# Router of a macaron block: bias in the exponential, top six before the division, shared products moved

## The edit

- The negated largest logit goes into the exponential as a per-token bias, and ScalarE reads the logits from PSUM, one instruction per chunk.
- The six largest are found among the exponentials, not among the softmax; the unused two places of the list stand ahead of the eight that `max` writes, so they are filled earlier. Sum and reciprocal come after the dense weights are handed over.
- The gathered values are read from PSUM, and the division by the sum is done behind the gather, in the addition of the mask and in the weights of the groups.
- The product with the second reciprocal and its spread to three copies are one instruction per half and chunk, and each half is handed over by itself.
- Of the shared expert's products, the up half of the second block stands behind the transpose, and the whole third block behind the gather.

```diff
@@ -499,7 +498,8 @@
             nc.gpsimd.memset(anti_wide[:, :], 0.0).then_inc(S["consts"], 1)
             nc.gpsimd.iota(pid[:, 0:1].bitcast(i32), pattern=[[0, 1]], base=0,
                            channel_multiplier=1).then_inc(S["pid"], 1)
-            nc.gpsimd.memset(sco[:, :, NE:NE + 2], -1.0).then_inc(S["pads_made"], 1)
+            nc.gpsimd.memset(lgt[:, :, NE:NE + 2], -1.0).then_inc(S["pads_made"], 1)
+            nc.gpsimd.memset(top8[:, :, 0:8 - TOPK], -1.0).then_inc(S["pads_made"], 1)
             pool.wait_ge(S["consts"], 6)
             nc.gpsimd.affine_select(out=ident[:, :], in_=ident[:, :], compare_op=ALU.not_equal, fill=1.0,
                                     base=0, pattern=[[-1, P]], channel_multiplier=1).then_inc(S["consts"], 1)
@@ -655,7 +655,9 @@
                 c0, c1 = chunks[0], chunks[-1] + 1
                 cols = slice(c0 * P, c1 * P)
                 act.wait_ge(S["rt_shift"], q + 1)
-                nc.scalar.activation(lgt[:, c0:c1, 0:NE], lgt[:, c0:c1, 0:NE], ACT.Exp).then_inc(S["rt_exp"], 1)
+                for n in chunks:
+                    nc.scalar.activation(lgt[:, n, 0:NE], pb[6][:, n * NE:(n + 1) * NE], ACT.Exp,
+                                         bias=mx[:, n:n + 1]).then_inc(S["rt_exp"], 1)
                 if q == 0:
                     for i in range(2):
                         split_routes(q, i)
@@ -999,7 +1001,7 @@
                 link(V.tensor_tensor(inv_f, inv_f, neg_f, ALU.add))
                 link(V.tensor_scalar(inv_f, inv_f, 0.0, float(NE - 1), ALU.max, ALU.min))
                 V.tensor_scalar(onehot[:, :], inv_f, pid_f, None, ALU.is_equal).then_inc(S["onehot_made"], 1)
-                dve.wait_ge(S["pads_made"], 1)
+                dve.wait_ge(S["pads_made"], 2)
 
             def ffn(q):
                 chunks, steps, at = PASS_CHUNKS[q], PASS_STEPS[q], FIRST_STEP[q]
@@ -1015,25 +1017,23 @@
                 if q == 0:
                     one_hot()
                 else:
-                    link(V.memset(sco[:, :, NE:NE + 2], -1.0))
+                    V.memset(top8[:, :, 0:8 - TOPK], -1.0)
+                    link(V.memset(lgt[:, :, NE:NE + 2], -1.0))
 
                 dve.wait_ge(S["rt_logits"], q + 1)
                 lg = pb[6][:, c0 * NE:c1 * NE].rearrange("p (n e) -> p n e", n=nc_)
-                link(V.reduce_max(mx[:, c], lg, AX.X))
-                V.tensor_tensor(lgt[:, c, 0:NE], lg, over(mx, NE), ALU.subtract).then_inc(S["rt_shift"], 1)
-                dve.wait_ge(S["rt_exp"], q + 1)
+                V.reduce_max(mx[:, c], lg, AX.X, negate=True).then_inc(S["rt_shift"], 1)
+
+                for j, n in enumerate(chunks):
+                    dve.wait_ge(S["rt_exp"], CHUNKS * q + j + 1)
+                    last = V.max(top8[:, n, 8 - TOPK:], lgt[:, n, 0:NE])
+                link(last)
+                for n in chunks:
+                    last = V.match_replace(sco[:, n, :], top8[:, n, 0:8], lgt[:, n, :], 0.0)
+                link(last)
+                V.tensor_tensor(wd[:, c], lgt[:, c, 0:NE], sco[:, c, 0:NE], ALU.subtract).then_inc(S["rt_wd"], 1)
                 link(V.reduce_sum(sm[:, c], lgt[:, c, 0:NE], AX.X))
                 link(V.reciprocal(sm[:, c], sm[:, c]))
-                link(V.tensor_tensor(sco[:, c, 0:NE], lgt[:, c, 0:NE], over(sm, NE), ALU.mult))
-
-                for n in chunks:
-                    last = V.max(top8[:, n, :], sco[:, n, 0:NE])
-                link(last)
-                link(V.memset(top8[:, :, TOPK:8], -1.0))
-                for n in chunks:
-                    last = V.match_replace(lgt[:, n, :], top8[:, n, :], sco[:, n, :], 0.0)
-                link(last)
-                V.tensor_tensor(wd[:, c], sco[:, c, 0:NE], lgt[:, c, 0:NE], ALU.subtract).then_inc(S["rt_wd"], 1)
 
                 V.memset(h2_both[64:P], 0.0).then_inc(S["rows_cleared"], 1)
 
@@ -1047,24 +1047,32 @@
                                     scale[64:P, 384:640], ALU.mult).then_inc(S["scaled"], 1)
 
                 dve.wait_ge(S["rt_flat"], q + 1)
-                fl, so = flat[:, c0 * F:c1 * F], soft[:, c0 * F:c1 * F]
+                fl = pb[7][:, W:W + nc_ * NE].rearrange("p (a k) -> p a k", k=K8)
+                so, of = soft[:, c0 * F:c1 * F], lambda v, j: v[:, j * F:(j + 1) * F]
                 su, mk_ = sums[:, c0 * F:c1 * F], mk[:, c0 * F:c1 * F]
                 mkb = mk_.unsqueeze(2).broadcast_to([P, nc_ * F, K8])
-                link(V.tensor_copy(fl, pb[7][:, W:W + nc_ * NE].rearrange("p (a k) -> p a k", k=K8)))
-                V.reduce_sum(su, fl, AX.X)
                 link(V.tensor_scalar(so, fl, 0.0, -1e9, ALU.is_equal, ALU.mult))
-                link(V.tensor_tensor(so, so, fl, ALU.add))
+                for j, n in enumerate(chunks):
+                    last = V.scalar_tensor_tensor(out=of(so, j), in0=of(fl, j), scalar=sm[:, n:n + 1], in1=of(so, j),
+                                                  op0=ALU.mult, op1=ALU.add)
+                link(last)
                 link(V.reduce_max(mk_, so, AX.X))
                 V.tensor_tensor(so, so, mkb, ALU.subtract).then_inc(S["rt_mshift"], 1)
-                V.tensor_scalar(half_scal[:, :, c].rearrange("p f n -> p n f"),
-                                su.rearrange("p (n f) -> p n f", n=nc_), 0.5, None, ALU.mult)
+                link(V.reduce_sum(su, fl, AX.X))
+                for j, n in enumerate(chunks):
+                    V.tensor_scalar(half_scal[:, :, n], of(su, j), sm[:, n:n + 1], 0.5, ALU.mult, ALU.mult)
                 dve.wait_ge(S["rt_mexp"], q + 1)
                 link(V.reduce_sum(mk_, so, AX.X))
                 link(V.reciprocal(mk_, mk_))
-                link(V.tensor_tensor(so, so, mkb, ALU.mult))
-                a0, a1 = c0 * NE // GR, c1 * NE // GR
-                V.tensor_copy(soft3[:, a0:a1], so.rearrange("p (a f) k -> p a (f k)", a=a1 - a0).unsqueeze(2)
-                              .broadcast_to([P, a1 - a0, 3, GR])).then_inc(S["rt_soft"], 1)
+
+                for a in range(NE // GR):
+                    for j, n in enumerate(chunks):
+                        fs = slice(j * F + a * GR // K8, j * F + (a + 1) * GR // K8)
+                        last = V.tensor_tensor(
+                            soft3[:, n * (NE // GR) + a].rearrange("p r (f k) -> p r f k", k=K8),
+                            so[:, fs].unsqueeze(1).broadcast_to([P, 3, GR // K8, K8]),
+                            mkb[:, fs].unsqueeze(1).broadcast_to([P, 3, GR // K8, K8]), ALU.mult)
+                    last.then_inc(S["rt_soft"], 1)
                 if q == 0:
                     scale_weights(0)
                 low = slice(2 * GR, 3 * GR)
@@ -1449,12 +1457,12 @@
 
                 if q == 0:
                     pe.wait_ge(S["shared_gu_in"], 16)
-                for m in range(SHT - 1):
-                    shared(m)
+                shared(0)
+                shared(1, [0])
 
                 pe.wait_ge(S["rt_wd"], q + 1)
                 turned(wd, S["rt_wdt_tr"])
-                shared(SHT - 1, [0])
+                shared(1, [1])
                 pe.wait_ge(S["rt_wdt"], q + 1)
                 if q == 0:
                     pe.wait_ge(S["onehot_made"], 1)
@@ -1462,10 +1470,10 @@
                     last = MM(pb[7][:, W + (n - c0) * NE:W + (n - c0 + 1) * NE], wdT[:, n * P:(n + 1) * P], onehot[:, :],
                               start=True, stop=True)
                 last.then_inc(S["rt_flat"], 1)
-                shared(SHT - 1, [1])
+                shared(SHT - 1)
                 warm(WARM_ROUTER, 6)
-                pe.wait_ge(S["rt_soft"], q + 1)
                 for a in range(NE // GR):
+                    pe.wait_ge(S["rt_soft"], 2 * q + a + 1)
                     for n in chunks:
                         last = nc.tensor.transpose(pb[6 + a][0:3 * GR, (n - c0) * P:(n - c0 + 1) * P],
                                                    soft3[:, n * (NE // GR) + a, :, :].rearrange("p r k -> p (r k)"), ident[:, :])
```

More of the change, by code:

```diff
@@ L298, in macaron_kernel @@
         sums, mk = carve(CHUNKS * F), carve(CHUNKS * F)
-        top8 = carve(CHUNKS, 8)
+        top8 = carve(CHUNKS, 16 - TOPK)
         half_scal = carve(F, CHUNKS)
         wd = carve(CHUNKS, NE)
-        flat = carve(CHUNKS * F, K8)
         soft = carve(CHUNKS * F, K8)
```

## The computation

```python
def _moe_forward(hidden_states, gate_weight, inv_mapping, ...):
    scores = jax.nn.softmax(x @ gate_weight.T, axis=-1)
    topk_w, topk_idx = jax.lax.top_k(scores, TOPK)
    w_dense = jnp.zeros((T, E), x.dtype).at[jnp.arange(T)[:, None], topk_idx].add(topk_w)
    flat = w_dense[:, inv_mapping]
    scalar = flat.sum(-1)
    soft = jax.nn.softmax(jnp.where(flat == 0, -1000000000.0, flat), axis=-1)
    ...
    outs = jax.vmap(expert, ...)(mask_up_W, gate_W, ..., soft)
    y = jnp.einsum('fth,tf->th', outs, scalar).reshape(b, s, h)
    sh = jax.nn.silu(hidden_states @ sh_gate_W.T) * (hidden_states @ sh_up_W.T) @ sh_down_W.T
    return y + sh

x = x + 0.5 * _L0_ffn_ref(_layernorm(x), ...)
x = x + _L0_attn_ref(_layernorm(x), ...)
x = x + 0.5 * _L0_ffn_ref(_layernorm(x), ...)
```

## Baseline

| | |
|---|---|
| time of three runs | 386.36 us median, 385.94 to 389.23 |
| the profiled execution's own time | 389.24 us |
| its span, slowest core (2) | 387.5 us; the eight cores 382.0 to 387.5 us |
| granted TensorE clock, core 2 | 0.978 of full speed |
| TensorE busy | 352.3 us, 91% |
| VectorE busy | 253.7 us, 65% |
| ScalarE busy | 185.3 us, 48% |
| GpSimd busy | 153.7 us, 40% |
| chain that ended last | PE 61%, ACT 13%, DVE 11%, DMA 5%, issue 4% |

### One profiled run, no edit

How to read it: one execution, slowest core, us unless ns; L and a number is a source line. 1 busy time by engine, 2 the same in 40 slices (tenths; PEclk the granted TensorE clock), 3 DMA queues, 4 the chain that set the end, 5 groups by cost and what they waited for, 6 DMA issues and landing times.

```text
span 387.5 us, 6525 instructions; the slowest of 8 cores (382.0 to 387.5 us)
## 1 busy us (share of the span) xinstructions
PE 352.3 (91%) x2205; PEld 310.5 (80%) x2205; DVE 253.7 (65%) x698; ACT 185.3 (48%) x389; POOL 153.7 (40%) x286
## 2 busy tenths in 40 slices
PE   6979999998988878899999999899988999979996
PEld 5767888887976767778888789796877977879995
DVE  4465454435788797966999687996766653463653
ACT  2241221112596557675678666695644845232110
POOL 8501121000031965628757359583297660002200
PEclk9889999999999998989999999999999999998999
DMA  6999985000050100403003130000300695000000
GB/s 152 235 327 318 333 293 159 31 0 0 3 188 2 29 0 2 163 3 81 2 1 104 62 109 1 2 3 0 98 13 0 189 326 146 3 0 2 2 0 14
DMA packets 13679, 32.87 MB, mean 85 GB/s; under 512 B 3408, under 2 KB 7248, under 8 KB 12112
## 3 DMA queue, kind: packets, MB, share of 16 engines
q1 hardware_dynamic: 13648, 32.47, 27.6%
HBM read 32.34 MB, written 0.13 MB: 84 GB/s over the span
## 4 chain that ended last, share of the span: by engine, by line
PE 61%; ACT 13%; DVE 11%; DMA 5%; issue 4%; SPq 3%; POOL 2%; ACTq 0%; POOLq 0%; DVEq 0%
PE pb L1719 8%; PE pb L1518 8%; PE pb L1608 7%; PE pb L1636 5%; DMA arena<-expert_w 5%; PE pb L1520 4%; PE pb L1623 3%; PE pb L1544 2%; PE pb L1543 2%; ACT arena L713 2%; PE pb L1505 2%; DVE arena L1261 2%; PE pb L1700 2%; PE pb L1530 2%; PE pb L1745 2%
## 5 line engine op out<-in xcount | busy, mean ns | idle before, releaser
L589 POOL TENSOR_TENSOR arena<-arena 128x256 f32<-128x256 f32 x56 | 40.1, 738 | 60.3 <-PE pb L1751 31.5
L1311 DVE SCALAR_TENSOR_TENSOR arena<-pb,arena 128x255 f32<-128x255 f32 (+2 forms) x144 | 50.9, 424 | 9.2 <-ACT arena L761 9.2
L1608 PE MATMUL pb<-arena 128*128 128x192 f32 x224 | 47.9, 340 | 2.9 <-POOL arena L568 2.9
L565 POOL TENSOR_TENSOR arena<-arena 128x256 f32<-128x256 f32 x56 | 39.2, 700 | 21.5 <-PE pb L1608 21.5
L1636 PE MATMUL pb<-arena 128*128 128x128 f32 x192 | 33.3, 290 | 9.6 <-ACT arena L713 9.2
L1608 PEld LDWEIGHTS pb<-arena 128*128 128x128 f32 x224 | 36.5, 193 | 4.7 <-POOL arena L568 4.1
L1719 PE MATMUL pb<-xnT,arena 128*128 128x256 f32 (+1 forms) x192 | 39.6, 353 | 0.5 <-ACT xnT L643 0.5
L1636 PEld LDWEIGHTS pb<-arena 128*128 128x128 f32 x192 | 27.2, 190 | 15.9 <-ACT arena L713 13.4
L1518 PE MATMUL pb<-arena 128*128 128x256 f32 (+1 forms) x192 | 39.4, 327 | 0.0
L1719 PEld LDWEIGHTS pb<-xnT,arena 128*128 128x128 f32 x192 | 32.7, 195 | 3.7 <-ACT xnT L643 0.7
L1518 PEld LDWEIGHTS pb<-arena 128*128 128x128 f32 x192 | 31.0, 191 | 3.0 <-DVE arena L1100 0.3
(11 more groups left out here) (215 smaller groups left out, 742.4 us busy)
## 6 DMA issues: line engine op xcount, KB each, us to landing
arena<-expert_w SPq DMA_DIRECT2D x12, 1088.0 KB, 18.8
arena<-head_w SPq DMA_DIRECT2D x4, 1536.0 KB, 7.3
arena<-expert_scale SPq DMA_DIRECT2D x12, 320.0 KB, 14.9
arena<-gate_w SPq DMA_DIRECT2D x4, 514.0 KB, 3.7
arena<-out_w SPq DMA_DIRECT2D x4, 512.5 KB, 5.8
arena<-route_w SPq DMA_DIRECT2D x12, 144.0 KB, 13.3
arena<-head_w SPq DMA_DIRECT2D x4, 256.0 KB, 3.2
shw<-shared_gu SPq DMA_DIRECT2D x1, 704.0 KB, 7.6
```

The lines of the kernel that those rows point to most:

```text
L565: nc.gpsimd.tensor_tensor(k2[:, :, 0:2 * nb], k2[:, :, 0:2 * nb], first.unsqueeze(3).broadcast_to([P, 2, 2 * nb, m]), ALU.mult).then_inc(S ...
L589: nc.gpsimd.tensor_tensor(r2, r2, by.unsqueeze(3).broadcast_to([P, QH, nb, m]), ALU.mult).then_inc(S["kr_scaled"], 1)
L1311: V.scalar_tensor_tensor(out=whole, in0=shifted_in, scalar=small[:, hp, h, 4 * z + i:4 * z + i + 1], in1=whole, op0=ALU.mult, op1=ALU.add) ...
L1608: last = MM(bank[:, hh].rearrange("p z (n m) -> p z n m", m=m), krp[l % 2][:, h, :], later, start=True, stop=True)
```

## Timing with the edit

The edit saved 0.77% of the run time.

| | before | after |
|---|---|---|
| median of nine runs of each | 388.10 us (385.94 to 414.72) | 384.36 us (383.33 to 407.10) |
| ratio, 95% interval | | 0.9923 (0.9894 to 0.9952) |
| profiled execution's own time | 389.24 us | 384.21 us |
| its span, slowest core | 387.5 us (core 2) | 382.4 us (core 6) |
| granted TensorE clock of that core | 0.978 | 0.987 |

The change makes the kernel 0.8% faster. Applied to the 388.1 us of before, the ratio makes a gain of 3.0 us, with an interval of 1.9 to 4.1 us. The longest runs of both kernels are of disturbed executions and count in no ratio.

What follows compares the result with a forecast made beforehand. The first pass was taken as bound by weights arriving, the last by waits through the router, then TensorE. 1.46 us sooner, about 0.3 lost, leaves 1.15: 386.36 - 1.15 gives 385.2 us, range 384.2 to 386.6.

Steps and rivals of the forecast that it cites:

- Nothing is gained in the first pass: First feed-forward pass: its end is set by weights arriving, so a router ending a microsecond sooner only lengthens VectorE's wait.
- The chain from the logits to the second exponential: Last pass's router: 1.06 us saved ahead of the six largest, 0.40 behind the gather, so exponential and table load 1.46 us sooner.
- TensorE doesn't follow all the way: Last router: moved shared products and warming products let the softmax transposes start near 344.1 instead of 345.05; 0.3 us lost.
- Everything behind keeps its length: Work behind the last router: TensorE bound, length unchanged, so the 1.15 us left of the router's gain carries through.
- The rival way, a later landing of weights on the slowest core: First pass: expert weights landing a microsecond or two later make the time 387.5 us; no chance of its own given.

## Review

### Why the direction was right and the size too small

The forecast was a gain of 1.15 us, all from the last router. Measured were 3.0 us (interval 1.9 to 4.1). The time after, 384.36 us, lies just inside the forecast's range of 384.2 to 386.6 us, but not because the sum was right: two parts of the gain were missing from it, while it started from 386.36 us, the median of three runs, where nine runs gave 388.10 us. From 388.10 us the same sum gives 386.95 us, outside the range. The two errors cancel for the most part, and that is luck. Averaged over all cores the span fell by 2.6 us (382.4 to 379.8), and that has three parts of similar size: 1.0 us from the shorter router, 0.7 us from one more GpSimd instruction (its own effect, 0.74 us when added to the old kernel and 0.73 us when taken from the new), and 0.9 us less lost to TensorE's half clock (span x (1 - mean granted clock), 3.43 to 2.56 us; from the scatter of the executions I estimate 0.45 us either way on this part). The third is worth 1.6 us to a core that it spares. The slowest core may gain more than the mean (3.0 against 2.6), as it is mostly one whose clock fell, but the interval holds both.

**Nothing is gained in the first pass.** Right. The pass ends 59.56 to 59.58 us behind the start of the third expert's scaling on seven of eight cores before and on five of eight after, the others up to 2.2 us later, and that scaling waits for its weights: 3.88 us on the slowest core before, 3.83 us after. The first routed product of this pass comes 0.9 us sooner too (20.25 us against 21.13, means of eight cores), and VectorE then waits for the same DMA.

**The chain from the logits to the second exponential.** Right, 0.12 us too large. The forecast was 1.46 us. The dense weights came 1.05 us sooner, as summed (1.06), though the exponential itself grew from 0.26 to 0.32 us with the bias and the read from PSUM. The Trainium skill (ScalarE: Activation LUTs, What ACT_TABLE_LOAD costs) puts a per-partition bias operand at about 93 ns; the trace shows 60 ns, for both edits together. The turning and gathering stayed, 1.18 us before and 1.20 us after. Behind the gather 0.30 us were gained, not 0.40: reading PSUM and multiplying made the two steps that stay longer, 0.58 us from the mask to the maximum where it was 0.48. Altogether the table load came 1.34 us sooner.

**TensorE doesn't follow all the way.** Right in kind and size. The transposes of the softmax were to start near 344.1 us instead of 345.05; they start 5.47 us behind the maximum where it was 6.40, which is 344.12 on the old trace. 0.3 us was the estimated loss; the first routed product came 1.00 us sooner on every core (12.91 to 11.91 us behind the end of attention), so 0.34 us were lost. With the shared products left in their old place and everything else changed the router took 11.64 us. Moving them costs 0.27 us; alone it gains nothing in the router (12.96 against 12.91 us).

**"Everything behind keeps its length".** This step failed. The forecast took the work behind the router as bound by TensorE and of fixed length. On six of eight cores of the profiled execution before, the granted clock over the 8 us behind the first routed product was 0.79, which is 2.4 GHz with a stretch at 1.2 GHz in it, and those cores took 40.9 us to the end. After, it was 1.00 on all eight, and they took 39.3 us. The fall begins 0.7 to 1.6 us behind the start of the routed products. What TensorE does ahead of it differs: before, TensorE stood idle 0.17 us, did two small transposes, and stood idle 1.11 us more. After, warming and shared products fill it up to the transposes, and one gap of 1.09 us is left. Four kernels with the single gap (1.09 to 1.19 us) had no core of 32 at half clock there. Four with two gaps had 12 of 32 (10 of 24 with 0.17 and 1.11 us, 2 of 8 with 0.06 and 1.31 us). Each half of the change closes the first gap by itself: the products moved alone, because the warming ends later; the shorter chain alone, because the softmax is ready sooner. Filling another gap, of 0.79 us and 5 us earlier, left 3 of 8 cores falling. So the clock is part of the gain, but a chance one: cores with the very same gaps fall or don't. That the first gap is what counts is read from this grouping; no run closed it and changed nothing else, and the kernel with the products moved alone, 0 of 8, comes nearest. The Trainium skill (TensorE: Matmul & The Clock Gate, What's actually happening) calls the count of slow products at a kernel's start "run-variable", as the gate's phase isn't tied to the kernel. The 12 of 32 agree with that.

**What the forecast left out.** It took attention as untouched. The change fills the two unused places of the list of the six largest on GpSimd, one instruction more, 120 us ahead of attention's first levels. With it GpSimd's first multiplication of the keys started 0.13 to 0.14 us behind the product that releases it, on 32 cores of four kernels. Without it that took 0.48 to 0.50 us on 32 cores of four others. The old router with that one instruction added started at 0.13 us, the new one with it removed at 0.48 us, so neither the router's arithmetic nor TensorE's order has a part. The late start (0.35 us) and a slower instruction behind it (1.13 against 0.84 us, 0.29 us) make 0.64 us, and attention without a fall of the clock took 237.95 us with them and 237.3 us without. The traces put an instruction fetch just there. On the 32 cores with the late start an instruction packet of 8 KB begins 0.6 to 0.9 us behind that start; on the 32 with the early start it comes 12.8 to 14.3 us ahead, beside the last GpSimd instructions in front of its long wait. When one GpSimd instruction was added to the old kernel, only GpSimd's list grew, and of the packets around there this one alone moved over the wait. So the packet is GpSimd's. The Trainium skill (Runtime: NRT & Kernel Launch, Instruction fetch mechanics) says that an engine's instructions are fetched in blocks and that the cost of a border is mostly hidden. A border crossed only after the long wait would explain the 0.35 us, which is then not hidden here. That step is inferred: the profile doesn't show GpSimd waiting for instructions, and no run moved the border further.

**The rival way, a later landing of weights on the slowest core,** which was to make the kernel slower (387.5 us), didn't come: the third landing let VectorE go on at 32.46 us before and 32.19 us after on the slowest cores. Its spread over cores, 28.1 to 32.7 us before and 28.2 to 32.2 us after, is larger than any part of the gain and, beside the falls of the clock, a reason why ratios of the slowest core are so wide here.

**What stays open.** With the late GpSimd start, attention had 30 falls of the clock on 32 cores; with the early one 17 on 32. If that is no chance, a part of the 0.9 us of clock belongs to the GpSimd instruction. Over all executions, adding the instruction to the old kernel lowered what the clock takes by 0.08 us (3.43 to 3.35) and removing it from the new raised it by 0.51 us (2.56 to 3.07); with the scatter named above the two don't contradict each other, and no run was made to settle it. And in the kernel with all but the moved products three cores without a fall took 237.8 us for attention, 0.5 us more than the fourth, from a point some 65 us into it; that was not followed up.

### To carry to other kernels

When a chain is shortened in a stretch where TensorE waits, look at the granted clock behind it, core by core, and not only at the chain: two gaps with little work between them went with a loss of 1.6 us on a third of the cores here, one gap as long as the second with none. When a gain is larger than its sum, split the spans of all cores by the copies between stages and compare the quickest cores; a stage without a single changed line can then be seen to have moved, down to the instruction. Judge effects below 1 us by such stage lengths and by means over cores, as the slowest core's time hides them.

### What the runs showed of the hardware

- One small GpSimd instruction more, 120 us ahead, moved a start on GpSimd by 0.35 us and attention by 0.65 us, on all cores, both ways (0.48 to 0.13 us when added, 0.14 to 0.48 us when removed). An instruction packet of 8 KB moved with it, from 0.6 to 0.9 us behind that start to 12.8 to 14.3 us ahead.
- A fall to half clock came 0.7 to 1.6 us behind the end of the gap, in the middle of dense products, and cost 1.6 us (40.9 against 39.3 us). Cores with gaps equal to 0.02 us fell or didn't.
